# Moving five weight splits of a mixture-of-experts stage from VectorE to GpSimd

## The chip, the cores and the metric

The kernel runs on one core of one Trainium2 chip. The metric is the device time of one execution in microseconds; of the kernel before it is 276.49 us, the median of three runs (276.31 to 276.71).

## The reference

Sixteen images of 3 x 96 x 96 are cut into 36 patches each and embedded in 192 channels; with two class tokens that makes 38 tokens for an image, 608 in all. One transformer block follows: layer norm, linear attention in three bands (local, strided, over anchors), projection and residual; then layer norm and a mixture of 8 experts, of which each token uses the two with the largest logits. Reduced to the part that matters here:

```
logits = xs @ Wg ;  topv, topi = top_k(softmax(logits), 2) ;  cw = topv / sum(topv)
for each expert e, on the tokens that chose it:
    h = relu(tokens @ W1[e] + b1[e])          # 192 -> 768
    y = h @ W2[e] + b2[e]                     # 768 -> 192
out = xs_before_norm + sum over the two choices of cw * y
```

## The kernel before

The 608 tokens are worked on in 6 groups of 3 images (114 tokens; the last group has one image, 38 tokens). A software pipeline over steps `t` carries the groups through attention; each engine has its own program, written out by hand, and the engines are ordered by semaphores alone. An instruction that waits holds everything behind it in its engine's program.

**Routing.** For each group DVE normalises the tokens (`tokens_out`, L981, into `row`), takes the logits from PE, ranks them (`route`, L1113 to L1126), and works out for each token and choice a slot in a table `sent` in DRAM (`send`, L1133 to L1145). POOL copies the row for the second choice (`copy_row`, L1510) and then issues two scatters for the group (`scatter`, L1517). SP waits for all twelve scatters and then loads tiles of 128 tokens from `sent` into `xs`.

**Experts.** 17 tiles of 128 slots are worked on (`TILES`): tile 0 to 7 are the first tiles of experts 0 to 7, and the 9 that follow belong to whichever expert still has tokens, by a small table `tab` that DVE makes (L1224 to L1239, on one partition). For each tile PE transposes the tokens (L862), multiplies by W1 (L881), transposes the result (L895) and multiplies by W2 (L906) for the tile before. ACT weighs the answer (L1450) and POOL adds it into `sums` in DRAM by an indirect DMA (L1552).

The product with W1 is made of three products in the type fp32r: high part of tokens by high part of weights, low part of tokens by high part of weights, high part of tokens by low part of weights. So tokens and weights are split. For the tokens ACT writes the high part `xhi` (`tokens_high`, L1442) and DVE the low part `xlo` (`tokens_low`, L1246). For the weights of each expert ACT writes `w1hi` (`weights_high`, L1375), and DVE subtracts it from `w1s` in place (`weights_low`, L1215): 97 partitions of 1536 elements, both inputs and the output in SBUF.

In the program before, ACT makes the high parts of experts 0 to 5 ahead of the tile loop and those of 6 and 7 in tiles 0 and 1. DVE makes the low parts of experts 0 and 1 ahead of the table `tab`, and that of expert j + 2 at the end of tile j. POOL takes no part in the splits; after its last scatter it has nothing to do until the first answer is weighed. PE waits for `ac_w1_high` and `dv_w1_low` ahead of tile j, for j below 8. On POOL the helper `link` waits for each instruction's own signal before the next is issued.

Of the kernel before, what the change touches and what calls it, by code (L numbers as in the profile page):

```python
# [27 lines left out]
F32 = mybir.dt.float32  # L28
# [33 lines left out]
ROW = D + 2  # L62
PASS = DF // 2
AHEAD = 4
NS = 6
EPS_LN = 1e-5
EPS_DEN = 1e-6
# [71 lines left out]
def build(nc, x, cls_tok, w_emb, b_emb, pos_emb, cls0, qkv_w, out_w, anchor_q, w_loc, w_str, w_glo,  # L139
# [5 lines left out]
    with ExitStack() as ctx:  # L145
# [5 lines left out]
        def sem(name):  # L151
            return ctx.enter_context(nc.semaphore(name))
# [239 lines left out]
        gp_masked_values = sem("gp_masked_values")  # L392
        gp_head_values = sem("gp_head_values")
        gp_row = sem("gp_row")

        block = ctx.enter_context(nc.Block())

# [112 lines left out]
        def _(pe):  # L510
# [405 lines left out]
            for j in range(TILES + 1):  # L916
                if j < E:
                    pe.wait_ge(ac_w1_high, j + 1)
                    pe.wait_ge(dv_w1_low, j + 1)
                    experts[j] = pe.value_load(own[0:1, j:j + 1], min_val=0, max_val=E - 1)  # L920
                elif j < TILES:
                    if j == E:
                        pe.wait_ge(dv_tab, 1)
                    experts[j] = pe.value_load(tab[0:1, 0, j - E:j - E + 1], min_val=0, max_val=E - 1)
                if j < TILES:
                    hidden(j, experts[j])
                if j == 1:
                    pe.wait_ge(w2_in, 16 * E)
                if j >= 1:
                    answers(j - 1, experts[j - 1])  # L930
                if j + 2 < TILES:
                    turn_tokens(j + 2)
                if j == 0:
                    pe.wait_ge(dv_first, GROUPS)
                if j < TILES:
                    turn_hidden(j)
# [3 lines left out]
        def _(ve):  # L940
# [275 lines left out]

            ve.wait_ge(pe_counts, 1)
            ve.tensor_copy(counts[:], ps[0][0:1, 0:E]).then_inc(dv_count, 1)
            ve.wait_ge(dv_count, 1)
            weights_low(0)  # L1220
            weights_low(1)

            count, start, end, rest = (tiles[:, k, :] for k in range(4))
            link(ve.tensor_tensor(full[:], counts[:].unsqueeze(2).broadcast_to([1, E, REGION - 1]),  # L1224
# [31 lines left out]
            for j in range(TILES):  # L1256
                ve.wait_ge(pe_hidden, 2 * j + 2)
                if j >= 1:
                    ve.wait_ge(pe_hidden_turned, 2 * j)
                ve.tensor_scalar(hid[:, PASS:DF], ps[3][:, 0:PASS], 0.0, None, ALU.max).then_inc(dv_hidden, 1)  # L1260
                if j + 2 < TILES:
                    tokens_low(j + 2)
                ve.wait_ge(pe_hidden_turned, 2 * j + 2)
                if j >= 1:
                    ve.wait_ge(pe_answers, j)
                ve.tensor_copy(hidT[:, 3:6, :].rearrange("p k t -> p (k t)"), ps[5][:, 0:PASS]).then_inc(dv_hidden_turned, 1)  # L1266
                if j + 2 < E:
                    weights_low(j + 2)

        @block.scalar
        def _(ac):
# [180 lines left out]
            weights_high(5)  # L1453
            tokens_high(0)
            tokens_high(1)
            for j in range(TILES):
                ac.wait_ge(pe_hidden, 2 * j + 1)
                if j >= 1:
                    ac.wait_ge(pe_hidden_turned, 2 * j - 1)
                ac.activation(hid[:, 0:PASS], ps[2][:, 0:PASS], ACT.Relu).then_inc(ac_hidden, 1)  # L1460
                if j >= 1:
                    weigh(j - 1)
                if j + 2 < TILES:
                    tokens_high(j + 2)
                if j + 6 < E:
                    weights_high(j + 6)
                ac.wait_ge(pe_hidden_turned, 2 * j + 1)
                if j >= 1:
                    ac.wait_ge(pe_answers, j)
                ac.activation(hidT[:, 0:3, :].rearrange("p k t -> p (k t)"), ps[4][:, 0:PASS], ACT.Copy).then_inc(ac_hidden_turned, 1)  # L1470
# [3 lines left out]
        @block.gpsimd  # L1474
        def _(po):
            linked = {}
            for k, w in enumerate((w_loc, w_str, w_glo)):
                po.dma_start(wv[:, k:k + 1], w.partition_broadcast(GTOK)).then_inc(wv_in, 16)
            for i in range(2):
                po.dma_start(anc[0][:, i, :], anchor_q.rearrange("o a (b d) -> (o a b) d", d=HD)[i * HA:(i + 1) * HA, :]).then_inc(anc_in, 16)  # L1480

            def link(ins, signal=gp):

                linked[id(signal)] = linked.get(id(signal), 0) + 1
                ins.then_inc(signal, 1)
                po.wait_ge(signal, linked[id(signal)])

            link(po.memset(ones[:], 1.0), gp_one)
            link(po.memset(xT[:].rearrange("p k (b s) -> p k b s", s=SEQ)[:, :, :, 0:2], 0.0), gp_class_zero)
            link(po.memset(posb[0:1, :], 0.0), gp_posb_zero)  # L1490
            link(po.memset(epsv[:], EPS_LN), gp_eps)
            po.wait_ge(dv_anchors, 2)
            po.wait_ge(consts_in, 16)
            for i in range(2):
                link(po.tensor_tensor(aqT[:, i], anc[3][:, i, :].unsqueeze(1).broadcast_to([HA, HH, HD]),
                                      ablk.rearrange("p (a d) -> p a d", d=HD), ALU.mult), gp_anchors)
            link(po.memset(ktok[96:GTOK + 1], 1.0), gp_ktok_one)
            link(po.memset(blank[:, 0:D + 1], 0.0))
            link(po.tensor_copy(blank[:, D + 1:ROW].bitcast(U32), const("number")[:, GROUPS:GROUPS + 1]), gp_blank)
            link(po.memset(qx[:], 0.0), gp_qx_zero)  # L1500
            link(po.tensor_copy(own[:], const("expert")), gp_own)
            link(po.memset(both[:], 0.0), gp_route_zero)
            link(po.memset(run[:, 0, :], 0.0), gp_route_zero)
            link(po.memset(w1s[HALF:HALF + 1, :, 0, :], 0.0), gp_bias_zero)

            def copy_row(g):

                n = group(g)[1]
                po.wait_ge(dv_x2, g + 1)
                link(po.tensor_copy(row[0:n, g, 1, 0:D], row[0:n, g, 0, 0:D]), gp_row)  # L1510

            def scatter(g):

                n = group(g)[1]
                po.wait_ge(dv_row, g + 1)
                for k in range(TOP):
                    po.indirect_dma_start(sent.rearrange("r p c -> (r p) c"),  # L1517
                                          bass.IndirectOffsetOnAxis(ap=index[0:n, g, k:k + 1], axis=0),
                                          row[0:n, g, k, :], None).then_inc(sent_in, 16)

            turning_over(po)
            for g in range(GROUPS):
                t0, n, imgs = group(g)
                if g >= 4:
                    copy_row(g - 4)
                po.wait_ge(ac_v, g + 1)
                if g >= 2:
                    po.wait_ge(pe_keys_values, 4 * (g - 1))
                for i in range(2):
                    v = vtok[0:n, g % 3, i * HALF:(i + 1) * HALF]  # L1530
                    link(po.tensor_tensor(vm[0:n, g % 2, i], v.unsqueeze(1).broadcast_to([n, 2 * PER, HALF]),  # L1531
                                          vmask[0:n, :].unsqueeze(2).broadcast_to([n, 2 * PER, HALF]), ALU.mult), gp_masked_values)
                if g == 0:
                    embedding_over(po)
                    link(po.memset(vexp[:], 0.0), gp_vexp_zero)
                if g >= 2:
                    po.wait_ge(pe_heads, g - 1)
                for hh in range(HH):
                    link(po.tensor_copy(  # L1539
                        vexp[0:n, g % 2].rearrange("p (i a) c -> p i a c", i=2)[:, :, hh, hh * HD:(hh + 1) * HD],  # L1540
                        vtok[0:n, g % 3].rearrange("p (i c) -> p i c", i=2)[:, :, hh * HD:(hh + 1) * HD]), gp_head_values)
            po.wait_ge(sent_blank, 16)
            for g in range(GROUPS - 4, GROUPS + 2):
                if g < GROUPS:
                    copy_row(g)
                scatter(g - 2)
            po.wait_ge(sums_in, 16 * (GROUPS + 1))
            for j in range(TILES):
                po.wait_ge(ac_answers, j + 1)
                if j >= 1:  # L1550
                    po.wait_ge(added, 16 * j)
                po.indirect_dma_start(sums, bass.IndirectOffsetOnAxis(ap=xs[:, j % NS, D + 1:ROW].bitcast(U32), axis=0),  # L1552
                                      ys[:, j % 2, :], None, compute_op=ALU.add).then_inc(added, 16)
            po.wait_ge(added, 16 * TILES)
# [24 lines left out]
```

## Time and profile before

| what | us |
|---|---|
| median of three runs | 276.49 |
| the profiled execution, its own time | 276.31 |
| its span | 274.5 |
| PE busy (1354 products) | 228.0, 83% |
| DVE busy | 144.7, 53% |
| ACT busy | 107.0, 39% |
| POOL busy | 81.2, 30% |

The span is the time from the first to the last instruction in the trace; what lies between it and the execution's own time is start and end of the program. Engines are PE (TensorE products, PEld its weight loads), DVE (VectorE), ACT (ScalarE), POOL (GpSimd) and SP (which issues DMAs). A busy share is an average over stages that have different limits. The chain of waits goes back from the last instruction to whatever released it, step by step, and so tells what set the end.

### The profile page before, as it was taken

How to read it: one execution, taken by the hardware profiler on the slowest of the kernel's cores; microseconds unless marked ns; L12 is line 12 of the kernel's file. 1: busy time of each engine (PE TensorE's matmuls, PEld its weight loads, DVE VectorE, ACT ScalarE, POOL GpSimd, SP SyncE). 2: the span in 40 equal slices, each digit the busy share in tenths (PEclk: the TensorE clock that was granted, in tenths of full speed). 3: DMA queues.
4: the chain of work that ended last, by engine and by line, in shares of the span. 5: the costliest groups of instructions: out<-in, count | busy, mean ns of one | idle time of the engine just before them, and what ended most of it. 6: DMA issues, size and time to landing. Idle time of an engine off the chain costs nothing.

```text
span 274.5 us, 4395 instructions
## 1 busy us (share of the span) xinstructions
PE 228.0 (83%) x1354; PEld 197.5 (72%) x1354; DVE 144.7 (53%) x435; ACT 107.0 (39%) x226; POOL 81.2 (30%) x107
## 2 busy tenths in 40 slices
PE   0579497796999999998999955199999999999950
PEld 0459476664697967786887752089999999999940
DVE  0451529768376859766365688766475322323200
ACT  0652245766134453825006477134332323323210
POOL 5009503082305050505002336102242332423331
PEclk9999889798699999999565555569999999999995
DMA  6999999990000000000001291320323232231213
GB/s 134 207 263 243 244 277 279 201 306 11 0 0 0 2 1 4 0 2 13 15 0 27 62 318 48 90 72 3 52 34 47 43 44 30 46 43 17 27 17 82
DMA packets 22831, 22.68 MB, mean 83 GB/s; under 512 B 2351, under 2 KB 20642, under 8 KB 22794
## 3 DMA queue, kind: packets, MB, share of 16 engines
q1 hardware_dynamic: 19098, 19.71, 29.3%
q0 software_dynamic: 3568, 2.64, 7.3%
q8 instruction: 12, 0.20, 0.3%
q10 hardware_dynamic: 144, 0.07, 0.1%
q14 instruction: 9, 0.07, 0.1%
HBM read 15.15 MB, written 7.72 MB: 83 GB/s over the span
## 4 chain that ended last, share of the span: by engine, by line
PE 67%; DVE 14%; DMA 6%; SPq 3%; issue 3%; POOL 2%; ACT 2%; DVEq 0%; ACTq 0%; POOLq 0%
PE ps L881 14%; PE ps L906 11%; PE ps L648 6%; PE ps L652 5%; PE ps L575 4%; PE ps L736 4%; PE ps L722 4%; PE ps L895 4%; PE ps L617 3%; SPq L448 3%; DMA posb<-in_L_tok_b_emb 3%; PE ps L631 2%; DVE xn L981 2%; PE ps L862 2%; DMA sent<-row,index 1%
## 5 line engine op out<-in xcount | busy, mean ns | idle before, releaser
L1552 POOL DMA_INDIRECT sums<-ys,xs x17 | 26.3, 1547 | 69.5 <-ACT ys L1450 69.5
L906 PE MATMUL ps<-w2s,hidT 128*128 x204 | 36.0, 326 | 0.9 <-DVE hidT L1266 0.9
L906 PEld LDWEIGHTS ps<-w2s,hidT 128*128 128x128 f32 x204 | 33.7, 189 | 1.1 <-issue 1.1
L881 PE MATMUL ps<-w1hi,xhi 96*128 x68 | 25.1, 370 | 1.1 <-ACT xhi L1442 0.6
L1450 ACT ACTIVATE ys<-ps,xs 128x192 f32<-128x192 f32 x17 | 7.2, 421 | 42.5 <-PE ps L906 42.5
L881 PE MATMUL ps<-w1s,xhi 96*128 x68 | 23.7, 348 | 0.0
L881 PE MATMUL ps<-w1hi,xlo 96*128 x68 | 23.5, 345 | 0.0
L1246 DVE TENSOR_TENSOR xlo<-ps,xhi 96x256 fp32r<-96x256 f32 x17 | 7.2, 421 | 30.4 <-ACT xhi L1442 30.3
L1517 POOL DMA_INDIRECT sent<-row,index x12 | 14.4, 1203 | 20.8 <-DVE row L1141 17.5
L1539 POOL COPY vexp<-vtok 114x32 f32<-114x32 f32 (+1 forms) x36 | 8.0, 222 | 42.5 <-PE ps L652 40.6
L648 PE MATMUL ps<-at,vexp 114*96 114x114 f32 (+1 forms) x144 | 20.5, 304 | 0.0
L648 PEld LDWEIGHTS ps<-at,vexp 114*96 114x96 f32 (+1 forms) x144 | 18.5, 201 | 1.5 <-DVE kvb L1069 0.6
L722 PE MATMUL ps<-vm,ktok 114*96 114x288 f32 (+1 forms) x48 | 16.0, 417 | 3.8 <-DVE kvb L1069 3.8
L1531 POOL TENSOR_TENSOR vm<-vtok,cst 114x576 f32<-114x576 f32 (+1 forms) x12 | 13.8, 1149 | 16.9 <-ACT vtok L1425 10.4
L1337 ACT ACTIVATE qlb<-ps,cst 96x228 f32<-96x228 f32 (+1 forms) x36 | 12.1, 426 | 17.1 <-PE ps L684 17.1
L1069 DVE TENSOR_TENSOR kvb<-ps,cst 96x288 f32<-96x288 f32 (+1 forms) x24 | 10.0, 417 | 15.6 <-PE ps L722 15.5
L1260 DVE TENSOR_SCALAR hid<-ps 128x384 f32<-128x384 f32 x17 | 9.4, 554 | 16.7 <-PE ps L881 16.7
L736 PE MATMUL ps<-qlb,kT 96*114 96x342 f32 (+1 forms) x48 | 17.5, 447 | 0.5 <-DVE h L989 0.5
L652 PE MATMUL ps<-qx,kvb 96*96 96x114 f32 (+1 forms) x128 | 16.9, 287 | 0.0
L575 PE MATMUL ps<-wemb,xT 128*114 128x192 f32 (+1 forms) x72 | 16.5, 395 | 0.0
L522 PE MATMUL ps<-cst,xr 96*128 96x96 f32 x36 | 7.1, 375 | 10.8 <-DVE xr L953 10.2
L652 PEld LDWEIGHTS ps<-qx,kvb 96*96 96x96 f32 x128 | 15.6, 186 | 0.3 <-issue 0.3
(185 smaller groups left out, 472.6 us busy)
## 6 DMA issues: line engine op xcount, KB each, us to landing
w1s<-in_L_ffn_W SPq DMA_DIRECT2D x8, 576.0 KB
w2s<-in_L_ffn_W SPq DMA_DIRECT2D x8, 576.0 KB, 8.6
sent<-blank SPq DMA_DIRECT2D x1, 3977.0 KB, 33.7
ximg<-in_x SPq DMA_DIRECT2D x18, 96.0 KB, 4.5
xs<-sent SPq DMA_DIRECT2D x17, 97.0 KB, 2.0
wemb<-in_L_tok_W_emb SPq DMA_DIRECT2D x1, 576.0 KB, 6.8
out<-sums SPq DMA_DIRECT2D x1, 456.0 KB, 3.7
qkvw<-in_L_attn_qkv_w SPq DMA_DIRECT2D x1, 432.0 KB, 9.2
```

The source lines that it names most:

```text
L575: last = pe.matmul(ps[6 + g % 2][0:n, 0:D], xT[:, k, t0:t0 + n], wemb[:, k, :], start=(k == 0), stop=(k == KCH - 1))
L648: pe.matmul(o, vexp[0:n, g % 2, i * HH + hh, :], at[0:n, g % 2, i * HH + hh, 0:w], start=(hh == 0), stop=False, skip_group_check=True)
L652: last = pe.matmul(o, kvb[:, g % 2, i, kind * PER + b, :], qx[:, g % 2, kind, i, b * GTOK:b * GTOK + w], start=False, stop=(kind == 1 and ...
L722: pe.matmul(ps[5][0:HALF, 0:imgs * HALF], ktok[0:n, g % KS, i * HALF:(i + 1) * HALF], vm[0:n, g % 2, i, kind * PER:kind * PER + imgs, :], ...
L736: pe.matmul(ps[6][0:n, 0:3 * n], kT[:, g % 3, i, 0:n], qlb[:, g % 2, i, 3 * (m % 2):3 * (m % 2) + 3, 0:n], start=True, stop=True).then_inc ...
L881: last = pe.matmul(ps[2 + c][:, 0:PASS], xx[0:p, j % 2, i, :], of_expert(ww[0:p, :, i, c * PASS:(c + 1) * PASS], expert), start=first_prod ...
L895: last = pe.transpose(ps[4 + c][:, k * 128:(k + 1) * 128], hid[:, (3 * c + k) * 128:(3 * c + k + 1) * 128], ident)
L906: last = pe.matmul(ps[6 + j % 2][:, 0:D], hidT[:, k, :], of_expert(w2s[:, :, k, :], expert), start=(k == 0), stop=(k == FCH - 1))
L1337: ins = ac.activation(qlb[:, g % 2, :, hh, 0:n], turned_q, ACT.Copy, scale=blk[:, hh * HD:hh * HD + 1])
L1517: po.indirect_dma_start(sent.rearrange("r p c -> (r p) c"), bass.IndirectOffsetOnAxis(ap=index[0:n, g, k:k + 1], axis=0), row[0:n, g, k, : ...
L1531: link(po.tensor_tensor(vm[0:n, g % 2, i], v.unsqueeze(1).broadcast_to([n, 2 * PER, HALF]), vmask[0:n, :].unsqueeze(2).broadcast_to([n, 2 ...
L1552: po.indirect_dma_start(sums, bass.IndirectOffsetOnAxis(ap=xs[:, j % NS, D + 1:ROW].bitcast(U32), axis=0), ys[:, j % 2, :], None, compute_ ...
```

## The change

Five of the eight subtracts that make the low part of W1 are put in POOL's program: that of expert 0 between POOL's scatters of groups 2 and 3, those of experts 2, 3, 4 and 5 behind its last scatter. DVE keeps expert 1 ahead of the table and experts 6 and 7 at the end of tiles 0 and 1. ACT makes the high parts of experts 6 and 7 ahead of the tile loop. PE waits for the semaphore of the engine that made the expert's low part.

```diff
+GP_SPLITS = (0, 2, 3, 4, 5)
+DV_SPLITS = (1, 6, 7)
...
                     pe.wait_ge(ac_w1_high, j + 1)
-                    pe.wait_ge(dv_w1_low, j + 1)
+                    if j in GP_SPLITS:
+                        pe.wait_ge(gp_w1_low, GP_SPLITS.index(j) + 1)
+                    else:
+                        pe.wait_ge(dv_w1_low, DV_SPLITS.index(j) + 1)
...
             ve.tensor_copy(counts[:], ps[0][0:1, 0:E]).then_inc(dv_count, 1)
+            weights_low(DV_SPLITS[0])
             ve.wait_ge(dv_count, 1)
-            weights_low(0)
-            weights_low(1)
...
-                if j + 2 < E:
-                    weights_low(j + 2)
+                if j + 1 < len(DV_SPLITS):
+                    weights_low(DV_SPLITS[j + 1])
...
             tokens_high(1)
+            weights_high(6)
+            weights_high(7)
...
-                if j + 6 < E:
-                    weights_high(j + 6)
...
+            def weights_low(e):
+
+                po.wait_ge(ac_w1_high, e + 1)
+                link(po.tensor_tensor(w1lo[:, e], w1s[:, e], w1hi[:, e].bitcast(F32), ALU.subtract), gp_w1_low)
...
             for g in range(GROUPS - 4, GROUPS + 2):
+                if g == GROUPS - 1:
+                    weights_low(GP_SPLITS[0])
                 if g < GROUPS:
                     copy_row(g)
                 scatter(g - 2)
+            for e in GP_SPLITS[1:]:
+                weights_low(e)
```

## Rows read from the trace of the kernel before

**Rows 1.** The page's chain of waits: its shares of the span by engine.

```profile
PE 67%; DVE 14%; DMA 6%; SPq 3%; issue 3%; POOL 2%; ACT 2%; DVEq 0%; ACTq 0%; POOLq 0%
```

**Rows 2.** Busy time in stretches: engines with instructions, then granted clock, DMA share, GB/s.

```profile
195.00:262.00 67.00, 67.00 (x437) 66.53 (x436) 25.25 (x43) 20.58 (x53) 20.64 (x14) 1.00 0.26 37
```

**Rows 3.** The chain of waits from the last scatter on: start us, us, what.

```profile
170.52 3.98 DMA sent<-row,index
...
182.49 0.41 PE ps L862 x2
...
189.28 2.08 PE ps L881 x12
...
194.19 2.09 PE ps L881 x12
...
253.15 2.09 PE ps L881 x12
```

**Rows 4.** Timeline, all engines, 155 to 159.1 us: start us, us, engine, line, operation.

```profile
155.09 1.47 ACT L1375 ACTIVATE w1hi<-w1s 97x1536 fp32r<-97x1536 f32 x1
155.20 1.11 POOL L1517 DMA_INDIRECT sent<-row,index  x1 [0.30 <-issue]
158.51 0.37 DVE L981 TENSOR_SCALAR row<-h,mv,rstd 38x192 f32<-38x192 f32 x1
158.94 0.34 POOL L1510 COPY row<-row 38x192 f32<-38x192 f32 x1 [2.63 <-DVE row L981]
159.05 0.32 DVE L1114 TENSOR_TENSOR cmpb<-cmpa,cst 114x64 f32<-114x64 f32 x1
```

**Rows 5.** Timeline, all engines, 166 to 180.6 us.

```profile
166.27 1.11 POOL L1517 DMA_INDIRECT sent<-row,index  x1 [3.95 <-DVE row L1141]
...
169.86 3.43 DVE L1215 TENSOR_TENSOR w1s<-w1s,w1hi 97x1536 fp32r<-97x1536 f32 x2
170.52 2.08 POOL L1517 DMA_INDIRECT sent<-row,index  x1 [0.30 <-issue]
173.21 0.17 DVE L1224 TENSOR_TENSOR full<-counts,cst 1x32 f32<-1x32 f32 x1
174.49 0.22 DVE L1233 TENSOR_TENSOR ge<-cst,tiles 1x72 f32<-1x72 f32 x1
175.91 0.16 DVE L1239 CAST tab<-tabf 1x18 int32<-1x18 f32 x1
177.20 0.86 ACT L1442 ACTIVATE xhi<-ps 96x256 fp32r<-96x256 f32 x2 [6.33 <-PE ps L862]
177.61 0.90 DVE L1246 TENSOR_TENSOR xlo<-ps,xhi 96x256 fp32r<-96x256 f32 x2 [1.54 <-ACT xhi L1442]
180.60 0.49 ACT L1460 ACTIVATE hid<-ps 128x384 f32<-128x384 f32 x1 [2.55 <-PE ps L881]
```

**Rows 6.** Groups by shape: count, busy us, mean ns of one, idle before.

```profile
L1531 POOL TENSOR_TENSOR vm<-vtok,cst 114x576 f32<-114x576 f32 x10 | 11.5, 1150 | 16.6 <-ACT vtok L1425 10.4 <-PE ps L722 5.7
L1495 POOL TENSOR_TENSOR aqT<-anc,cst 72x96 f32<-72x96 f32 x2 | 0.7, 348 | 15.0 <-DVE anc L970 14.9
```

**Rows 7.** Timeline of POOL and DVE, 26 to 44.4 us; then L981's durations, min/median/max.

```profile
26.14 5.21 POOL L1504 MEMSET w1s<- 1x6144 f32 x1
...
28.18 3.29 DVE L981 TENSOR_SCALAR xn<-h,mv,rstd 114x192 f32<-114x192 f32 x1
...
41.79 2.38 POOL L1531 TENSOR_TENSOR vm<-vtok,cst 114x576 f32<-114x576 f32 x2 [10.44 <-ACT vtok L1425]
...
42.29 0.77 DVE L981 TENSOR_SCALAR xn<-h,mv,rstd 114x192 f32<-114x192 f32 x1
...
43.85 0.53 DVE L1024 TENSOR_TENSOR prod<-qtok,aqs 114x192 f32<-114x192 f32 x1
...
L1024 DVE TENSOR_TENSOR prod<-qtok,aqs x6: 336/350/534, 43.9 to 105.9; 114x192 f32<-114x192 f32 x5, 38x192 f32<-38x192 f32 x1
L981 DVE TENSOR_SCALAR row<-h,mv,rstd x6: 372/379/380, 90.7 to 158.5; 114x192 f32<-114x192 f32 x5, 38x192 f32<-38x192 f32 x1
```

More of the change, by code:

```diff
@@ L394, in build @@
         gp_row = sem("gp_row")
+        gp_w1_low = sem("gp_w1_low")
         block = ctx.enter_context(nc.Block())
```

## The prediction

> **What bounds the kernel now.** I read the shares of the chain of waits first, then the busy time in stretches, then the chain and the timeline around the edits. The shares give TensorE 67% of the chain and DVE 14% [rows 1]: a change that lightens DVE and ScalarE pays only where these stand in that chain. In the expert loop they don't. From 195 to 262 us PE is busy for all of 67.00 us at the full granted clock (1.00, so the 2.4 GHz level), while DVE has 25.25 us and ACT 20.58 us of work [rows 2]. In the chain the products of tiles 2 and 3 stand at 189.28 and 194.19 and those of tile 15 at 253.15 [rows 3]: a period of 4.91 us between the first two and (253.15 - 189.28)/13 = 4.91 over all. Tiles 0 to 5 carry a subtract on DVE, and those of them from 189 us on run no slower than the later ones.
>
> Ahead of the loop it is otherwise. The routing of the last two groups runs on DVE without a pause. It starts behind the normalisation of group 5 (L981 at 158.51) [rows 4], ends with L1141, and releases the four last scatters of POOL, from 166.27 on [rows 5]; the last is issued at 170.52 and its data is there 3.98 us later [rows 3]. Then come the token tiles, PE's transposes, the high part on ACT (177.20), the low part on DVE (177.61) and tile 0's products [rows 5]. The reader should see two different slacks here. L981 has none: what delays it delays the loop. DVE's tile table (L1224 at 173.21 to L1239 at 175.91) has 1.5 us [rows 5]: DVE then waits for ACT until 177.61. But the table stands ahead of the low part of tile 0 in DVE's program, so once it is later than that it is in the chain too.
>
> **What goes.** Eight subtracts of 1.7 us on DVE (two take 3.43 [rows 5]) become three; one of them leaves the stretch before the loop, four leave the loop. In the loop the cover is PE's own 67 of 67 us, so the four are worth 0. Ahead of it the one that leaves (1.7 us) moves the table from 173.21 to about 171.6 and by itself brings nothing, as the low part of tile 0 waits for ACT. The last two high parts move ahead of the loop on ACT: two of 1.47 us behind 178.06, done at 181.0, where ACT's first job in the loop began at 180.60 [rows 5]. PE needs that result only behind its 12 products and a transpose, at 182.49 [rows 3], and 181.0 + 0.49 is before that: 0. In PE's program a wait for another semaphore replaces one, 0.
>
> **What is added: five subtracts on POOL, and their price.** No row shows this one. The nearest is L1531: 576 elements from two SBUF tensors in 1150 ns, and L1495: 96 in 348 ns [rows 6]. Their slope, 1.67 ns an element, gives 348 + 1440 x 1.67 = 2.75 us as the lower end. Scaling L1495 by elements gives 5.57 us as the far upper end. Scaling L1531 in the same way gives 1150 x 1536/576 = 3.07 us. I take 3.07: it is the larger row, and its operands repeat where these are all distinct, which argues against the lower end. (The Trainium skill, GPSIMD Engine Reference, section "Performance versus the Vector engine", has 4497 ns for 2048 elements of a two-input operation; by it an estimate for 1536 is 3.37 us, and the sum below would be 283.1 us instead of 281.9. No row here shows it.)
>
> **What POOL's reads do to DVE.** This is where the profile speaks against the change. L981, an SBUF to SBUF tensor_scalar of 192 elements, takes 372 to 380 ns in its "row" form. In its "xn" form it took 3.29 us from 28.18, against POOL's memset that ran from 26.14 to 31.35, and 0.77 us from 42.29, against POOL's product that began at 41.79 [rows 7]: both times it ended 0.1 us behind the POOL instruction. L1024, with two SBUF inputs, took 0.53 us from 43.85 instead of 0.34, against the second product [rows 7]. Small operations are held as well: L1114 (64 elements) begins at 159.05 and ends just behind POOL's copy of 158.94 + 0.34 [rows 4]. It works the other way too: the last scatter's issue took 2.08 us instead of 1.11, ending 1.0 us behind the end of DVE's first subtract [rows 5]. So whoever comes second stands until the other's instruction is over. A POOL instruction of 1.15 us or less hardly shows; one of 3.07 us will.
>
> **First hit, expert 0.** POOL's wait is met when ACT ends the first high part, 155.09 + 1.47 = 156.56; POOL has ended its scatters by 156.31 [rows 4]. So the subtract runs from 156.60 to 159.67, across the start of L981 at 158.51. L981 ends 0.11 behind it, at 159.78 instead of 158.88: +0.90. DVE is without slack up to the last scatter, POOL's copy of row 5 follows L981 in either case, and its scatters of group 3 have 3.95 us of idle behind them [rows 5]. All of the 0.90 arrives at the loop.
>
> **Second hit, experts 2 to 5.** From here times are those of before, to which the 0.90 comes. DVE's subtract of expert 1 ends at 171.57, the table starts, and POOL's last scatter ends at 172.60 [rows 5]. POOL's subtracts start at once, since their high parts are done: 172.67 to 175.74, to 178.88, to 182.02, to 185.16, with gaps of 0.07 (two L1531 take 2.38 us for 2 x 1.15 [rows 6, 7]). By 172.8 the table has come to L1231 or L1233 (1.1 to 1.3 us from its start, as at 173.21 to 174.49 before [rows 5]). Six operations that POOL can hold are left: L1233, L1234, L1236 to L1239 (two SBUF inputs, or SBUF to SBUF like L981). In each gap of POOL the one held goes through. The next comes about 0.2 us later, which is close to the time in which POOL's next instruction has begun to read (a gap of 0.07 and part of its fixed cost, 348 - 96 x 1.67 = 0.19 us). I take two for each gap: L1233 and L1234 behind the first subtract, L1236 and L1237 behind the second, L1238 and L1239 behind the third. The table then ends at 182.02 + 0.25, the low part of tile 0 starts at 182.3 instead of 177.61: +4.7. The low part itself reads PSUM and one SBUF tensor and isn't held.
>
> **Sum.** 0.90 + 4.7 = 5.6 us on 276.31, the profiled execution's own time (its span of 274.5 and 1.8 around it): 281.9. The median of the three runs is 276.49, 0.18 above it; I forecast 282.0. The likeliest case's own range, with a subtract of 2.75 to 3.5 us, is 280.6 to 283.7 (four times the change of its price goes into the sum).
>
> **The rivals.**
> - One table operation for a gap, not two, at least once: the table needs the fourth subtract as well, 185.16 + 0.25 - 177.61 = 7.8, with 0.90 that is 8.7: 285.0. For it: the gap is that narrow. Against it: the operations on nine elements are shorter than the rows I go by.
> - Three or more in a gap: the table is over behind the second subtract, near 179.4, +1.8 and 0.90: 279.1. For it: POOL may read later behind its start than I take, and these operations have few elements. Against it: DVE starts one only each 0.2 us, and two such steps are more than the gap and all of POOL's fixed cost, 0.07 + 0.19.
> - Only the first hit: the table is through before POOL reads (POOL would have to be 1.7 us late behind its last scatter, where 0.30 is what it leaves between two [rows 4]), 277.2.
> - The change does not do what I fear: operations on one partition are not held and expert 0 slips by. 276.4, no change. Against it: L1114 and L981.
> - Faster: the last scatter's issue, stretched by 0.97 us [rows 5], escapes. With a single subtract on DVE it would be free if that has ended when the scatter reads; then the loop starts up to 0.97 earlier, 275.3. The point that decides is whether DVE's subtract (169.8 to 171.57) is over by 170.6. It isn't, since DVE and POOL are moved by the same 0.90.
>
> **Numbers.** Chances: forecast 0.42; one for a gap 0.15; three or more 0.14; first hit only 0.11; nothing 0.12; the escaped scatter 0.06. What can be told from no change is 0.2% or 0.55 us. Slower is the sum of the first four, 0.82, same 0.12, faster 0.06. The range reaches from the first hit alone, 277.0, to the fourth subtract, 285.3, and leaves out the last two cases.
>
> **What would show it.** The DVE row of L981 near 158.5 should read about 1.3 us instead of 0.37, and the chain's last scatter should be 0.9 later. In the table three rows should read 2.5 us or more, in step with POOL's subtracts, and PE's first product should wait for DVE's low part, not ACT's high part. The loop's period should still be 4.91 us. I'm wrong if the table's rows stay at 0.2 us beside running POOL subtracts, if a subtract on POOL is under 2 us (L981 then goes free), or if the loop itself becomes shorter.

## The result, and the profile after

The changed kernel takes 286.86 us, the median of four runs (283.96 to 289.57), against 276.40 before (276.24 to 276.71). Over the executions in the faster of the chip's two states, the profiled ones with them, the ratio is 1.034 with a 95% interval of 1.026 to 1.042, so 3.4% slower (the two medians over all runs give 3.8%). The direction was forecast, and so was the mechanism, but not how many operations it would hold. The size was not: 282.0 was predicted, with a range up to 285.3, which the median lies 1.6 us above.

The executions of the changed kernel differ by 5.6 us, and a median is a blunt tool for what follows. The traces offer a sharper one: the stretch from DVE's residual of group 5 (the row `h<-ps,h 38x192`) to PE's first product of tile 0. Everything that the change touches and that isn't hidden lies in it, and the granted clock is 0.50 all through it in every trace, up to where tile 0 starts. Its two ends, from the timelines of DVE and PE, first of the kernel before and then of the changed one:

```profile
157.01 0.35 DVE L1085 TENSOR_TENSOR h<-ps,h 38x192 f32<-38x192 f32 x1 [1.19 <-PE ps L631]
178.28 0.68 PE L881 MATMUL ps<-w1hi,xhi 96*128 x1 [0.64 <-ACT xhi L1442]
```

```profile
154.09 0.35 DVE L1091 TENSOR_TENSOR h<-ps,h 38x192 f32<-38x192 f32 x1 [1.19 <-PE ps L634]
186.80 0.69 PE L884 MATMUL ps<-w1hi,xhi 96*128 x1 [10.60 <-DVE xlo L1251]
```

The last bracket is the engine's idle time before the row, and what ended it. The stretch was 178.28 - 157.01 = 21.27 us before. It is 186.80 - 154.09 = 32.71 us in the changed kernel, 11.44 us more. From tile 0's first product to the end of the span it is 96.22 us before and 96.3 after, so the expert loop neither gained nor lost more than 0.1 us.

The chain of waits of the changed kernel, by engine:

```profile
PE 61%; DVE 24%; DMA 4%; SPq 3%; issue 3%; ACT 1%; POOL 1%; DVEq 0%; ACTq 0%; POOLq 0%
```

DVE had 14% [rows 1]. Its new pieces stand in the timeline of DVE and POOL, changed kernel, 153 to 187 us (start us, us, engine, line; DVE's lines are moved by 5 or 6 against those of before, so the table's L1232 here is L1227 there; POOL's scatter L1517 is L1527):

```profile
153.73 3.42 POOL L1520 TENSOR_TENSOR w1s<-w1s,w1hi 97x1536 fp32r<-97x1536 f32 x1 [0.34 <-ACT w1hi L1380]
155.59 1.66 DVE L987 TENSOR_SCALAR row<-h,mv,rstd 38x192 f32<-38x192 f32 x1
...
169.01 2.08 POOL L1527 DMA_INDIRECT sent<-row,index  x1 [0.30 <-issue]
171.11 13.92 POOL L1520 TENSOR_TENSOR w1s<-w1s,w1hi 97x1536 fp32r<-97x1536 f32 x4
...
170.44 4.18 DVE L1232 TENSOR_TENSOR ge<-tiles,cst 1x64 f32<-1x64 f32 x1
174.66 0.21 DVE L1234 TENSOR_REDUCE tiles<-ge 1x8 f32<-1x64 f32 x1
174.90 3.15 DVE L1235 TENSOR_TENSOR tiles<-tiles 1x8 f32<-1x8 f32 x1
178.09 0.16 DVE L1236 TENSOR_SCALAR tiles<-tiles 1x8 f32<-1x8 f32 x1
178.28 3.34 DVE L1238 TENSOR_TENSOR ge<-cst,tiles 1x72 f32<-1x72 f32 x1
181.65 3.46 DVE L1239 TENSOR_TENSOR ge<-ge,tiles 1x72 f32<-1x72 f32 x1
185.15 0.29 DVE L1240 TENSOR_REDUCE tabf<-ge 1x18 f32<-1x144 f32 x1
...
186.06 0.17 DVE L1244 CAST tab<-tabf 1x18 int32<-1x18 f32 x1
```

Read the first two rows together. POOL's subtract ends at 157.15 and L987 at 157.25; the same instruction took 0.37 us before [rows 4]. That is the first hit. Then look at when the four long rows of DVE's table (L1232, L1235, L1238, L1239) end: 174.62, 178.05, 181.62, 185.11. POOL's four subtracts of 3.42 us with gaps of 0.08 end at 174.53, 178.03, 181.53 and 185.03. Each held operation works on at most 72 numbers of one partition and is over 0.02 to 0.1 us behind a POOL instruction. That is the second hit, four times.

What PE waited for stands in the two rows of tile 0's first product, above. Before, it waited for ACT's high part (L1442). Now it waits for DVE's low part (L1251), which stands behind the table in DVE's program. The expert loop, busy time in a stretch of the changed kernel (order as in [rows 2]):

```profile
200.00:270.00 70.00, 70.00 (x457) 69.51 (x456) 20.58 (x43) 21.55 (x55) 21.65 (x14) 1.00 0.28 38
```

PE is busy for 70 of 70 us at full clock, as it was for 67 of 67 [rows 2], and the period of the later tiles is 4.91 us in both (202.71 to 261.67 us for twelve tiles of the changed kernel, in its chain of waits).

### The profile page after: what moved, and what is told of

Same layout as the page of the kernel before. It is cut to its first block, busy times and chain, and to the rows that moved or that the text cites. A ratio compares the mean times of both kernels' runs of the same rounds, so it can differ in the third digit from the quotient of the medians.

```text
span 283.1 us, 4398 instructions
## 1 busy us (share of the span) xinstructions
PE 222.3 (79%) x1354; PEld 191.9 (68%) x1354; DVE 151.7 (54%) x430; ACT 107.1 (38%) x226; POOL 98.4 (35%) x112
## 4 chain that ended last, share of the span: by engine, by line
PE 61%; DVE 24%; DMA 4%; SPq 3%; issue 3%; ACT 1%; POOL 1%; DVEq 0%; ACTq 0%; POOLq 0%
PE ps L884 13%; PE ps L909 11%; PE ps L578 4%; PE ps L651 4%; PE ps L898 4%; PE ps L655 4%; PE ps L739 4%; PE ps L725 3%; PE ps L620 3%; DMA posb<-in_L_tok_b_emb 3%; SPq L451 3%; PE ps L634 2%; DVE xn L987 2%; DVE ge L1232 1%; DMA sums<-ys,xs 1%
## 5 line engine op out<-in xcount | busy, mean ns | idle before, releaser
L1251 DVE TENSOR_TENSOR xlo<-ps,xhi 96x256 fp32r<-96x256 f32 x17 | 7.0, 419 | 29.7 <-ACT xhi L1447 29.7
L884 PEld LDWEIGHTS ps<-w1hi,xhi 96*128 96x128 f32 x68 | 13.3, 196 | 11.4 <-issue 11.4
L1527 POOL DMA_INDIRECT sent<-row,index x12 | 14.5, 1205 | 18.1 <-DVE row L1147 14.8
L725 PE MATMUL ps<-vm,ktok 114*96 114x288 f32 (+1 forms) x48 | 15.0, 394 | 5.0 <-DVE kvb L1075 5.0
L651 PE MATMUL ps<-at,vexp 114*96 114x114 f32 (+1 forms) x144 | 18.2, 281 | 0.0
L1467 ACT ACTIVATE hid<-ps 128x384 f32<-128x384 f32 x17 | 8.3, 491 | 24.0 <-PE ps L884 24.0
L1520 POOL TENSOR_TENSOR w1s<-w1s,w1hi 97x1536 fp32r<-97x1536 f32 x5 | 17.1, 3421 | 0.6 <-ACT w1hi L1380 0.3
L578 PE MATMUL ps<-wemb,xT 128*114 128x192 f32 (+1 forms) x72 | 17.2, 407 | 0.0
L651 PEld LDWEIGHTS ps<-at,vexp 114*96 114x96 f32 (+1 forms) x144 | 16.4, 181 | 1.1 <-issue 0.8
L739 PE MATMUL ps<-qlb,kT 96*114 96x342 f32 (+1 forms) x48 | 16.7, 429 | 0.5 <-DVE h L995 0.5
```

Of the source, the lines that this page charges most:

```text
L578: last = pe.matmul(ps[6 + g % 2][0:n, 0:D], xT[:, k, t0:t0 + n], wemb[:, k, :], start=(k == 0), stop=(k == KCH - 1))
L651: pe.matmul(o, vexp[0:n, g % 2, i * HH + hh, :], at[0:n, g % 2, i * HH + hh, 0:w], start=(hh == 0), stop=False, skip_group_check=True)
L725: pe.matmul(ps[5][0:HALF, 0:imgs * HALF], ktok[0:n, g % KS, i * HALF:(i + 1) * HALF], vm[0:n, g % 2, i, kind * PER:kind * PER + imgs, :], ...
L739: pe.matmul(ps[6][0:n, 0:3 * n], kT[:, g % 3, i, 0:n], qlb[:, g % 2, i, 3 * (m % 2):3 * (m % 2) + 3, 0:n], start=True, stop=True).then_inc ...
L884: last = pe.matmul(ps[2 + c][:, 0:PASS], xx[0:p, j % 2, i, :], of_expert(ww[0:p, :, i, c * PASS:(c + 1) * PASS], expert), start=first_prod ...
L1520: link(po.tensor_tensor(w1lo[:, e], w1s[:, e], w1hi[:, e].bitcast(F32), ALU.subtract), gp_w1_low)
```

## The experiments

All traces in one table. "Stretch" is from group 5's residual on DVE to tile 0's first product on PE, and the next column its difference to the 21.27 us of before. The times are of runs beside their own runs of the kernel before, whose median is in brackets. For changed_again, fills, gate and one_block the time is that of a single execution.

| kernel | stretch | more than before | time (before) |
|---|---|---|---|
| changed | 32.71 | +11.44 | 286.86 (276.40) |
| changed_again (a second trace) | 32.70 | +11.43 | 287.84 (275.16) |
| late_four | 22.72 | +1.45 | 277.23 (276.19) |
| both_out | 21.30 | +0.03 | 273.57 (276.19) |
| zero_dve | 32.06 | +10.79 | 290.66 (276.19) |
| pieces | 24.06 | +2.79 | 277.47 (275.16) |
| fills | 22.99 | +1.72 | 275.38 (275.16) |
| gate | 31.90 | +10.63 | 290.69 (275.83) |
| one_block | 33.04 | +11.77 | 288.64 (275.83) |
| table_first | 20.34 | -0.93 | 275.13 (276.19) |
| table_first_again | 20.27 | -1.00 | 274.74 (275.83) |

On these other chips the kernel before itself varied, from 272.3 to 281.2 us. So the stretch decides below, and the times only where they differ by several us.

**changed_again: a second trace.**

> The changed kernel once more, for a second trace of it: whether the two hits repeat to the tenth of a us, and whether what varies between its executions (284 to 289.6 us) lies in TensorE's granted clock ahead of the expert stage. Theory: from the residual of group 5 to the first product of tile 0 it is 32.7 us in every execution, and the rest of the difference is the point at which the clock falls between 130 and 150 us. Rival: the held operations vary from execution to execution.

The stretch is 32.70 us against 32.71, and the four held rows are 4.17, 3.16, 3.34 and 3.46 us: the theory holds. What differs is ahead of it: the residual stands at 156.64 instead of 154.09. The granted clock from 130 to 140 us was 1.00 in the first trace, and 0.61 and 0.50 in the two halves of it in the second. In the changed kernel, busy time from 130 to 140 us reads

```profile
130.00:140.00 10.00, 8.44 (x75) 7.07 (x74) 6.90 (x37) 1.61 (x5) 0.35 (x2) 1.00 0.04 11
```

and in the kernel before

```profile
130.00:140.00 10.00, 9.46 (x51) 7.97 (x50) 4.19 (x22) 0.29 (x1) 0.50 (x2) 0.58 0.04 11
```

The third number from the end is the granted clock. No edit of the change lies there, and PE was about as busy ahead of the fall in both: 3.98 of the 5 us up to 140 in the changed kernel, 3.90 of the 5 us up to 130 in the kernel before.

**late_four: keep expert 0 on POOL, start the four later.**

```diff
             scatter(g - 2)
+            po.wait_ge(dv_x_low, 2)
             for e in GP_SPLITS[1:]:
                 weights_low(e)
```

> The changed kernel, but POOL starts the subtracts of experts 2 to 5 only when DVE has made the low part of the first two token tiles, so behind DVE's whole tile table. Theory (each POOL subtract holds at most one or two DVE operations, for its whole 3.42 us): the table's rows go back to 0.2 us each, the second hit is gone, and only the first is left (DVE's normalisation of group 5, 1.66 us instead of 0.37, so 1.3 us): 276.4 + 1.3 = 277.7 us. Rival 1 (the extra time is TensorE's clock or the loop): most of the 8 to 10 us stays, over 283. Rival 2 (subtracts beside the tile loop cost as well, by DVE's work in tiles 0 to 2 or by POOL's later first addition): 278.5 to 281.

The stretch is +1.45 us, so 11.44 - 1.45 = 9.99 us of the loss is the second hit, removed by one wait. The timeline of DVE and POOL, late_four:

```profile
154.83 1.66 DVE L987 TENSOR_SCALAR row<-h,mv,rstd 38x192 f32<-38x192 f32 x1
...
168.23 2.08 POOL L1527 DMA_INDIRECT sent<-row,index  x1 [0.30 <-issue]
...
169.68 0.21 DVE L1232 TENSOR_TENSOR ge<-tiles,cst 1x64 f32<-1x64 f32 x1
...
176.31 16.90 POOL L1520 TENSOR_TENSOR w1s<-w1s,w1hi 97x1536 fp32r<-97x1536 f32 x4 [6.00 <-DVE xlo L1251]
193.50 1.63 POOL L1567 DMA_INDIRECT sums<-ys,xs  x1 [0.28 <-POOL w1s L1520]
```

L987 is held as before the edit, L1232 isn't. The four subtracts now take 16.90 us instead of 13.92, since DVE's own subtracts hold them and are held (2.79 us for one), and POOL's first addition waits for them; the rest of the span is 96.65 us against 96.22, so rival 2 has at most 0.4 us of what it claimed. (The changed kernel's own two traces have 96.3 and 96.7 there, so even that isn't shown.) The measured ratio is 1.000 (0.994 to 1.007): it holds the theory's 1.005 as well as no change, so the times can't tell 1.3 us.

**both_out: expert 0 back on DVE as well.**

```diff
-GP_SPLITS = (0, 2, 3, 4, 5)
-DV_SPLITS = (1, 6, 7)
+GP_SPLITS = (2, 3, 4, 5)
+DV_SPLITS = (0, 1, 6, 7)
```

> As the run before it, and the subtract of expert 0 is again on DVE ahead of the table: POOL makes only experts 2 to 5, behind the low parts of the first two token tiles. Theory: neither hit is left and the four subtracts in the loop were worth nothing on DVE, so 276.4 us, no change against the kernel before (275.9 to 276.9); the difference to the run with expert 0 on POOL is the first hit, 1.3 us. Rival (DVE's relief in the loop pays): under 275.9. Rival (POOL's subtracts cost something beside the loop): over 277.

The stretch is 21.30 us, +0.03: nothing of the loss is left. The difference to late_four is 1.42 us, the first hit. Four subtracts fewer on DVE in the loop brought nothing: the rest of the span in the trace is 96.86 us, not less than 96.22. The median of the times, 273.57 us, is under the 275.9 that the rival "DVE's relief in the loop pays" had named. But it is the median of seven executions at 272.7 to 273.6 and six at 276.8 to 280.1, and the ratio, 0.996 (0.990 to 1.001), holds no change; with a loop that isn't shorter, the rival isn't supported. ACT's two high parts are ahead of the loop in this run too, so moving them cost nothing.

**zero_dve: only expert 0 back on DVE.**

> The changed kernel with expert 0's subtract back on DVE, ahead of the table as before; POOL does experts 2 to 5 straight behind its last scatter. Theory: the first hit (1.3 us) goes, but the table now starts 1.75 us later and still meets all four POOL subtracts, three or four of its operations being held to the end of one each; the low part of tile 0 comes about 1.5 us behind the end of the fourth subtract, near 11 us late: 287 to 288 us, so hardly better than the changed kernel. Rival (the two hits simply add): 1.3 us below the changed kernel, about 285.5 to 286.5.

The stretch is 32.06, +10.79, so removing a hit of 1.4 us gave 0.65. The two do not add. The timeline of DVE, zero_dve:

```profile
176.79 3.40 DVE L1230 TENSOR_TENSOR full<-counts,cst 1x32 f32<-1x32 f32 x1
180.23 0.17 DVE L1232 TENSOR_REDUCE tiles<-full 1x8 f32<-1x32 f32 x1
180.44 3.30 DVE L1233 TENSOR_TENSOR ge<-tiles,cst 1x64 f32<-1x64 f32 x1
...
184.01 3.16 DVE L1236 TENSOR_TENSOR tiles<-tiles 1x8 f32<-1x8 f32 x1
...
187.40 3.33 DVE L1239 TENSOR_TENSOR ge<-cst,tiles 1x72 f32<-1x72 f32 x1
```

The table starts later, beside POOL's first subtract, and from its first operation on is held four times again, to the end of the fourth subtract. The expectation of 11 us in the stretch held; its 287 to 288 us did not (290.66). The trace accounts for 3.6 us of that: this execution's residual stands at 160.62, where the kernel before had 157.01. Its four executions all lie between 289.62 and 290.99 us; why none of them was earlier isn't shown.

**pieces: the same work on POOL in instructions of a quarter.**

```diff
-                link(po.tensor_tensor(w1lo[:, e], w1s[:, e], ...), gp_w1_low)
+                for i in range(2):
+                    for c in range(2):
+                        s = slice(c * PASS, (c + 1) * PASS)
+                        link(po.tensor_tensor(w1lo[:, e, i, s], w1s[:, e, i, s], ...), gp_w1_low)
```

> The changed kernel with each POOL subtract cut in four of 384 elements, signalled one by one: the same elements on POOL, instructions of about 1.0 us instead of 3.42, and 17 us in all for experts 2 to 5 instead of 13.9. Theory (a held DVE operation waits for the end of one POOL instruction and then passes): each of the table's held operations costs at most 1.1 us, the first hit at most 1.1 us and likely under 0.5; the low part of tile 0 is 2 to 3.7 us late: 278.4 to 280.5 us. Rival (POOL keeps the port for as long as it has work, or the wait is for all its work): 287 us or more.

PE's wait is changed with it, to four signals for each expert. The stretch is +2.79 us, in the 2 to 3.7 of the theory, though POOL now works for 18.80 us behind its last scatter instead of 13.92. The timeline of DVE, pieces:

```profile
170.27 1.75 DVE L1232 TENSOR_TENSOR ge<-tiles,cst 1x64 f32<-1x64 f32 x1
...
172.29 0.72 DVE L1235 TENSOR_TENSOR tiles<-tiles 1x8 f32<-1x8 f32 x1
...
173.24 0.91 DVE L1238 TENSOR_TENSOR ge<-cst,tiles 1x72 f32<-1x72 f32 x1
174.19 1.04 DVE L1239 TENSOR_TENSOR ge<-ge,tiles 1x72 f32<-1x72 f32 x1
```

The ratio of the times is 1.008 (0.999 to 1.017). More work on POOL and a quarter of the loss: what counts is the length of one POOL instruction times the number of operations held, not POOL's load.

**one_block: the same work in one instruction of 6144 elements.**

> The changed kernel with experts 2 to 5 subtracted by POOL in one instruction of 6144 elements, about 13.1 us, in place of four. Theory (a held operation stands to the end of the POOL instruction, then all that follow are free): exactly one row of the table reads 13 us or more, the rest stay at 0.2, and the table ends about 2 us behind POOL: from the residual of group 5 to tile 0's first product it is 32.7 to 33.8 us, as long as with four. Rival (the port changes hands within an instruction): the held operation is over far sooner and the stretch is under 30 us.

One row holds it all, as expected (timeline of DVE and POOL, one_block):

```profile
173.68 13.88 DVE L1232 TENSOR_TENSOR ge<-tiles,cst 1x64 f32<-1x64 f32 x1
...
174.34 13.13 POOL L1560 TENSOR_TENSOR w1s<-w1s,w1hi 97x6144 fp32r<-97x6144 f32 x1
```

An operation of 0.21 us stood for 13.88, to 0.09 behind POOL's end at 187.47. The rows of the table behind it take 0.15 to 0.29 us each. So the two engines do not take turns inside an instruction.

**fills: POOL writes, and reads nothing.**

> The changed kernel with POOL's four subtracts of experts 2 to 5 replaced by four fills of the same tiles with zero (1536 elements each, about 1.3 us, written only, nothing read), so that the low parts of these experts are left out of the products. Theory (what is held is the second read of DVE's two-input operations, behind a POOL instruction that reads): the table's tensor_tensor rows stay at 0.2 us beside the fills, while a tensor_scalar or cast from SBUF to SBUF can be held to a fill's end, as L981 was by a fill in the kernel before. Rival (any POOL instruction holds any of these operations): the tensor_tensor rows beside a fill read up to 1.3 us as well. The time by either is 277.5 to 279.5 us.

The timeline of DVE and POOL, fills:

```profile
170.48 0.21 DVE L1232 TENSOR_TENSOR ge<-tiles,cst 1x64 f32<-1x64 f32 x1
...
171.16 1.38 DVE L1236 TENSOR_SCALAR tiles<-tiles 1x8 f32<-1x8 f32 x1
172.57 0.22 DVE L1238 TENSOR_TENSOR ge<-cst,tiles 1x72 f32<-1x72 f32 x1
172.83 0.22 DVE L1239 TENSOR_TENSOR ge<-ge,tiles 1x72 f32<-1x72 f32 x1
...
174.00 1.40 DVE L1243 TENSOR_SCALAR tabf<-tabf 1x9 f32<-1x9 f32 x1
175.44 1.41 DVE L1244 CAST tab<-tabf 1x18 int32<-1x18 f32 x1
...
171.12 5.70 POOL L1561 MEMSET w1s<- 97x1536 f32 x4
```

Beside a fill every tensor_tensor takes its 0.2 us, and what is held is a tensor_scalar or a cast from SBUF to SBUF. Beside a subtract the tensor_tensor waits, and a tensor_scalar waits too (L987 above, L1243 in the run gate). So it looks as if two things were shared with POOL: the second read of a two-input operation, and whatever a one-input operation uses in addition. The stretch is +1.72 us, of which the run leaves the first hit in place (1.42); the time of its single execution, 275.38 us, lies under the expected 277.5 to 279.5. By the Trainium skill, SBUF — State Buffer, section "Who interferes with whom", a DVE instruction with two SBUF inputs contends with a GpSimd instruction that reads SBUF but not with one that only writes, and copies, casts and tensor_scalar in their two-port modes contend with GpSimd. Here the traces agree, with 0.21 us beside fills against 4.18 beside subtracts for the tensor_tensor L1232, and 1.38 to 1.41 us for the one-input operations beside fills.

**gate: a wait between the last scatter and the subtract of expert 2.**

```diff
+            link(po.memset(epsv[:], EPS_LN), gp_eps)
             for e in GP_SPLITS[1:]:
                 weights_low(e)
```

> The changed kernel with a fill of one column (about 0.1 us) between POOL's last scatter and the subtract of expert 2, whose end POOL waits for. In the changed kernel the table's third operation was held from 170.5 us, 0.6 us ahead of the subtract's recorded start at 171.11, though the same operation passes beside the same scatter where no subtract stands behind it. Theory (parts of POOL go on to the subtract, and hold DVE, while the scatter is still being issued): with the wait in between, the third operation (ge) takes 0.2 us again and the first one held stands 3 operations later, so that the low part of tile 0 comes where it did or a few tenths of a us later, as the four subtracts still hold one operation each. Rival (the scatter itself holds it): the third operation is held in this run too, at the same distance from the scatter.

The rival falls. The timeline of DVE and POOL, gate:

```profile
176.99 0.21 DVE L1232 TENSOR_TENSOR ge<-tiles,cst 1x64 f32<-1x64 f32 x1
...
177.87 3.46 DVE L1238 TENSOR_TENSOR ge<-cst,tiles 1x72 f32<-1x72 f32 x1
...
188.50 3.27 DVE L1243 TENSOR_SCALAR tabf<-tabf 1x9 f32<-1x9 f32 x1
...
175.55 2.08 POOL L1527 DMA_INDIRECT sent<-row,index  x1 [0.30 <-issue]
177.63 0.12 POOL L1559 MEMSET epsv<- 114x1 f32 x1
```

L1232 begins 1.44 us behind the start of the same scatter, as in the changed kernel (1.43), and passes. So it was not the scatter that held it there but the subtract behind it, 0.5 to 0.7 us ahead of that subtract's recorded start at 171.11. With the gate four other operations are held (L1238, L1239, L1241, L1243), still one for each subtract, and the stretch is 0.8 us shorter because less of the table is left behind the fourth. I had expected the same or a few tenths more.

**table_first: an edit of the kernel before.**

```diff
-            weights_low(0)
-            weights_low(1)
             ...
             ve.tensor_copy(tab[:], tabf[:]).then_inc(dv_tab, 1)
+            weights_low(0)
+            weights_low(1)
```

> The kernel before, with one edit: DVE makes its tile table first and the subtracts of experts 0 and 1 behind it. Theory (a DVE subtract with two inputs in SBUF holds POOL's scatter): the last scatter's issue falls from 2.08 to about 1.1 us, its data lands about 1 us earlier, and since table and subtracts (2.9 + 3.5 us) still end before the low part of tile 0 is wanted, the kernel gains up to 0.97 us: 275.5 us. Rival 1 (small table operations hold and are held by the scatter, so that DVE is late for the low part): 276.2 to 277. Rival 2 (the landing of the scattered data, not the issue, sets the time): 276.4.

> The kernel before with DVE's tile table ahead of the subtracts of experts 0 and 1, once more, for more runs. Theory: the last scatter's issue takes 1.1 us and the stretch from the residual of group 5 to tile 0's first product is 20.3 us instead of 21.3; the time is 0.93 us (0.34%) below the kernel before, in a spread of 8 us that comes from TensorE's clock, so that the ratio's interval will hold 0.9966 and may hold 1. Rival (the gain of the first run, 1.3%, is real): the ratio is again near 0.987.

The timeline of POOL, table_first:

```profile
170.23 1.10 POOL L1517 DMA_INDIRECT sent<-row,index  x1 [0.30 <-issue]
```

The last scatter's issue is 1.10 us (1.09 in the second run) instead of 2.08 [rows 5], and the stretch is 20.34 and 20.27 us, 0.93 and 1.00 us less than before. This is the contention from its other side, and getting rid of it is worth about 1 us on the path. In time, the first set gave a ratio of 0.987 (0.977 to 0.998), the second, with twice the runs, 0.995 (0.990 to 1.001). The second holds the 0.9966 that the trace supports; that the edit makes the kernel faster is shown for the stretch, and for the whole only as likely.

## Why the prediction was wrong in size

Point by point, by its own steps:

- **The loop gives nothing: right.** both_out has the four subtracts out of DVE's loop and gains nothing.
- **First hit: right, 1.4 us instead of 0.90.** L987 was held from its start to 0.10 behind POOL's end, as the step said. The price of the subtract was too low: 3.42 us, not 3.07. That makes 3.42 - 2.17 = 1.25 of it; the row L987 has 1.66 - 0.37 = 1.29, and late_four against both_out has 1.42. The product L1531 [rows 6], whose operands repeat, was the wrong row to scale. The estimate worked out from the Trainium skill, GPSIMD Engine Reference, section "Performance versus the Vector engine", 3.37 us for 1536 elements, was the better one; the trace agrees with it, with 3.42.
- **Second hit: the place and the kind right, the count wrong.** The step "I take two for each gap ... behind the third" failed. By it the table needed three subtracts, and it took four, one held operation for each, which is the rival that I gave 0.15. Two reasons, both in rows, with the lines of the changed kernel (five above those of the prediction). The first subtract began to hold DVE at about 170.5, not from its recorded start (gate shows it), so L1232 was already caught and the count began two operations that can be held earlier. And a second tensor_tensor never passed in the gap in which the first was let go: L1239 begins at 181.65, 0.04 behind the start of the fourth subtract, and is held. What did pass behind a held one was a tensor_scalar (L1236 behind L1235), begun at 178.09, 0.02 ahead of the third subtract's start. The second reason is the one that counts: with the first removed, in gate, four operations are still held, and the stretch is only 0.8 us shorter.
- **The end of the table: mis-sized.** I gave 0.25 us from the last subtract's end to the start of the low part. It was 186.14 - 185.03 = 1.1, since the last held operation was not the table's last: five more had to follow L1239.

Summed by the prediction's own formula, 4 x 3.42 - 6.70 = 6.98 us; with the fourth subtract and its gap (3.50) and the longer end (0.9) it is 11.4, the measured 11.44; the sizes are taken from the trace here, so this accounts for the loss and forecasts nothing. With 276.3 this is 287.7 us, near the median of 286.86; that the profiled execution took less (284.80 us, its span is 283.1) goes with the clock's later fall ahead of the stretch, as its residual stands at 154.09, 2.9 us before the 157.01 of the kernel before.

The rivals "only the first hit", "nothing" and "the escaped scatter" fell. The last scatter's issue is 2.08 us in the changed kernel as well. "Three or more in a gap" fell too: in no timeline did a second tensor_tensor pass in a gap between two of POOL's whole subtracts.

## What to carry to other kernels

- The same kernel's clock fell from 1.00 to 0.50 near 130 us in one execution and near 140 in another, and over the twelve traces of these kernels group 5's residual stands anywhere from 153.3 to 160.6 us, earlier where the clock stayed at 1.00 for longer. An effect of 1 us is seen in a stretch of the trace and not in a median of a dozen runs. What sets the moment of the fall stays open.
